# A recurrence of 512 steps on one core: fewer filling matmuls, an earlier tanh and an earlier softmax scaling

## The chip, the cores and the metric

The kernel runs on one core of a Trainium2 chip. The metric is device time in microseconds (us) of one execution. TensorE (PE) multiplies matrices into PSUM, VectorE (DVE), ScalarE (ACT) and GpSimd (POOL) do elementwise work, SyncE (SP) issues transfers. The engines run side by side and wait for each other on semaphores only.

## The reference

A stack of four layers on x, 4 batches of 512 tokens of width 128, each added to its input:

```python
x = x + L0_xcond(layernorm(x), cond, ctx, ...)   # self attention, attention to ctx, gated feed forward
x = x + L0_ffn(layernorm(x), ...)                # causal attention (16 heads of 64, l2 norms), then 8 experts, all used
x = x + L1_xcond(layernorm(x), ctx, cond, ...)   # a recurrence over the 512 tokens
x = x + L1_ffn(layernorm(x), ...)                # 8 experts, each takes its best tokens
```

The third layer sets the length of the program. It is a gated recurrent unit that attends to the 77 context rows at every token:

```python
def step(h, x_t):                                 # h: 4 x 128
    score = einsum('bsh,bh->bs', ctx, h @ W)
    attn = softmax(score); context = einsum('bs,bsh->bh', attn, ctx)
    gx = concat([x_t, context]) @ kernel + bias;  gh = h @ recurrent_kernel
    z = sigmoid(xz + hz); r = sigmoid(xr + hr); cand = tanh(xh + r * hh)
    return z * h + (1 - z) * cand
```

In the second layer a token row depends only on rows before it, so the rows of a token tile (128 tokens) can be finished while the recurrence works on the tile before.

## The kernel before, in words

Up to 1000 us the kernel runs the first layer, and the second one for token tile 0. Then `recurrence` (L1433) runs 512 steps. Beside them, in the idle time of the engines, it runs the second layer for token tiles 1, 2 and 3. Here g stands for that tile, and t for the step.

A step is one chain over all engines, and the next begins when the DVE scan at L2546 has written the new state. PE computes the scores (L2004, and turned once more at L2009), and the state's own products (L2015). DVE takes the maximum (L2515), ACT the exponential (L2182). PE multiplies with the context tables (`gate_products`, L1755, into `ps_r` and `ps_cz`). DVE adds (L2528, L2531), ACT takes tanh (L2185, L2187), and DVE forms the candidate's argument with a scan (L2535, "c_in"), which reads two SBUF tiles. ACT takes tanh (L2189), DVE turns it (L2542), and the scan at L2546, again with two SBUF tiles, gives the next state. The mask matmul (L2001) opens `ps_t` for the next step.

What runs beside is placed by step numbers written down in tables. `STAGES` gives the stage of each part of an attention unit (one pair of heads of one batch), and units start every `PACE[g]` steps, 2 for tiles 1 and 2, and 3 for tile 3. `chunks_at(t, s)` gives the chunk of expert work that is at stage s in step t, one chunk a step, 32 chunks a tile. Every engine has fixed places in a step for this work. On PE it is `after_gates`, behind L1755: `up` (L1771), `down` (L1783), transposes of the probabilities (L1830), and others. One kind of transpose stands in `ahead_of_gates`, before L1755. On ACT it is `after_exp`, behind the exponential, with `square` (L2035), and `after_candidate`, behind the last activation, with `unit_input` (L2030) and `tangent` (L2042). On POOL it is `after_history`, behind two small operations on the new state (L2262, L2266): `argument` (L2198 and L2200, which make the argument of the gelu's tanh out of the square), `qk_norms`, and `scale_probs` (L2234, L2238), which divides the probabilities by their sum.

With these tables 163 of the 512 steps have nothing for PE in `after_gates`, by the count that the function returns. In these PE runs six filling matmuls (`fill_in`, L1750: bf16, 256 columns, into spare columns of `ps_ox`) before the mask matmul. They compute nothing that is used. I call them idle steps here. They are the steps 71 to 76, 181 to 186, 225, 320, 322, 323, 325 to 330, 367 to 378 and 383 to 511.

`scale_probs` waits for two things before it scales: its own reciprocal, and c_in of the same step.

Of the kernel before, what the change touches and what calls it, by code (L numbers as in the profile page):

```python
# [16 lines left out]
P = 128  # L17
# [1459 lines left out]
def recurrence(nc, x_t, score_w, gate_w, h_w, x_w, mask_l, mask_r, h0_t, spare, x_products, later):  # L1477
# [14 lines left out]
    with ExitStack() as ctx:  # L1492
# [159 lines left out]
        def units_at(t, stage):  # L1652

            for g, at in ATTENTION.items():
                n, rest = divmod(t - at - STAGES[PACE[g]][stage], PACE[g])
                if rest == 0 and 0 <= n < U:
                    yield g, n, (g - 1) * U + n
# [27 lines left out]
        def gating_at(t, first):  # L1685

            for at, g in enumerate(GATING):
                if t == GATING[g] + first:
                    yield at, g
# [57 lines left out]
        def _(pe):  # L1747
# [187 lines left out]
            def after_gates(t):  # L1935
                busy = False
                for g, b, n in bulk_at(t):
                    x_rows_of(g, b, n)
                    busy = True
# [6 lines left out]
                for at, norm in norms_at(t, 4):  # L1946
                    if norm[1] != "h":
                        turn_rows(at, norm)
                for g, n, m in units_at(t, "project"):
                    project(g, n, m)  # L1950
                    busy = True
# [21 lines left out]
                for at, g in gating_at(t, 5):  # L1973
                    gate_logits(at, g)
                for at, g in gating_at(t, 8):
                    turn_gates(at, g)
                for at, g in gating_at(t, 9):
                    gate_biases(at, g)
                for g in history_at(t, 0):
                    turn_history(g)  # L1980
                for at, do in ((CHOICE, choice_logits), (CHOICE + 7, turn_choice), (TURN, turn_lists)):
                    if t == at:
                        do()
                return busy

            pe.wait_ge(s_init, n_init)
            for t in range(S):
                if t and not after_gates(t - 1):
                    pe.wait_ge(s_own, t)
                    for i in range(6):  # L1990
                        fill_in(2 * P, ps_ox)
                wait_positive(pe, s_own, t)
# [7 lines left out]
                wait_positive(pe, s_precz, t)  # L2000
                pe.matmul(ps_t, mask_l, mask_r, start=True, stop=False, skip_group_check=True)  # L2001
                pe.wait_ge(s_h, t + 1)
                for b in range(B):
# [20 lines left out]
        def _(act):  # L2024
# [119 lines left out]
            def after_candidate(t):  # L2144
                for g, b, n in bulk_at(t):
                    take_x_rows(g, b, n)
                for g, n, m in chunks_at(t, 2):
                    tangent(g, n, m)
                for g, n, m in chunks_at(t, 0):
                    unit_input(g, n, m)  # L2150
                for g, n, m in units_at(t, "squares"):
                    square_qk(g, n, m)
# [42 lines left out]
        def _(pool):  # L2195
# [35 lines left out]

            def scale_probs(t, g, n, m, j):
                pool.wait_ge(s_aexp, 2 * m + j + 1)
                pool.tensor_tensor(arsum[:, j:j + 1], asum[:, j:j + 1], inverse[:, 0:1], ALU.pow).then_inc(s_art, 1)  # L2234
                pool.wait_ge(s_art, 2 * m + j + 1)
                row = probs[:, j, 0:(g + 1) * P]
                pool.wait_ge(s_cin, t + 1)
                pool.tensor_scalar(row, row, arsum[:, j:j + 1], None, ALU.mult).then_inc(s_apn, 1)  # L2238

            def after_history(t):  # L2240
# [6 lines left out]
                for at, g in gating_at(t, 5):  # L2247
                    shift_rows(at, g)
                for g, n, m in chunks_at(t, 2):
                    argument(g, n, m)  # L2250
                for g, n, m in units_at(t, "sums"):
                    qk_norms(g, n, m)
                for j in range(2):
                    for g, n, m in units_at(t, f"scale{j}"):
                        scale_probs(t, g, n, m, j)
                for at, norm in norms_at(t, 2):
# [775 lines left out]
```

## Time and profile before

| | |
|---|---|
| median of 3 runs (lowest, highest) | 2948.87 us (2942.17, 2949.32) |
| the profiled execution's own time | 2949.32 us |
| its span, first to last instruction | 2947.5 us |
| mean granted TensorE clock | 0.971 of full |
| busy share PE, DVE, ACT, POOL | 86%, 65%, 54%, 34% |

The span is the time between the first and the last instruction of the core, the rest of the execution's time lies around it. A granted clock of 1.00 is the upper of TensorE's two levels (2.4 GHz), and 0.50 the lower (1.2 GHz). A stretch with a value between had some of each. Busy shares are means over stages that have different limits, and PE's waits within a step don't show in them.

### The profile page before, as it was taken

Reading aid. Unit: us, or ns where it says so; the run is one execution under the profiler, and the core shown is the slowest. Engines: PE = TensorE matmul, PEld = TensorE weight load, DVE = VectorE, ACT = ScalarE, POOL = GpSimd, SP = SyncE. Lnnn points to the kernel's source line nnn. Section 1 sums busy time; section 2 is a strip of 40 time slices with the busy share of each in tenths; the row PEclk is TensorE's granted clock in tenths of the full one; section 3 lists DMA queues with packets and bytes.
Section 4 is the critical chain, followed back from the end, with each engine's and each line's share of the span. In section 5 each row is a group of like instructions: output and inputs, shape, how many; then the busy total and the mean of one; then the engine's idle time right before and its main releaser. Section 6 shows DMA issues by size and latency. Waiting matters only on the chain. (4 is left out here: it accounts for less than half of the span.)

```text
span 2947.5 us, 138912 instructions
## 1 busy us (share of the span) xinstructions
PE 2529.2 (86%) x57923; PEld 1728.6 (59%) x57924; DVE 1907.2 (65%) x7220; ACT 1580.4 (54%) x5266; POOL 994.3 (34%) x1992
## 2 busy tenths in 40 slices
PE   7999999987798799888899898999989877777769
PEld 4666666666455465566566565666656655444448
DVE  4666666775452577767677677677767765776553
ACT  4666666633353366666666576666647533333322
POOL 2000000042010166555677455666635411001125
PEclk9999999999897899999999999999999999999989
DMA  4000000000001100001100011000001000000013
GB/s 148 5 5 5 5 7 5 2 12 1 9 19 52 55 14 18 15 20 42 32 15 17 11 35 34 25 13 14 7 7 34 14 19 6 7 7 7 6 47 84
DMA packets 51922, 64.86 MB, mean 22 GB/s; under 512 B 7447, under 2 KB 36580, under 8 KB 51172
## 3 DMA queue, kind: packets, MB, share of 16 engines
q1 hardware_dynamic: 47204, 50.33, 5.6%
q8 instruction: 460, 7.54, 1.0%
q0 software_dynamic: 4096, 5.67, 1.0%
q14 instruction: 162, 1.33, 0.1%
HBM read 46.38 MB, written 9.60 MB: 19 GB/s over the span
## 5 line engine op out<-in xcount | busy, mean ns | idle before, releaser
L2262 POOL TENSOR_TENSOR gru_terms<-gru_states,gru_signs 128x8 f32<-128x8 f32 x512 | 104.0, 203 | 813.3 <-DVE gru_states L2546 706.2
L2182 ACT ACTIVATE gru_p_t<-gru_ps_tc,gru_negmax 128x12 f32<-128x12 f32 x512 | 138.8, 271 | 374.6 <-DVE gru_negmax L2515 356.1
L2004 PE MATMUL gru_ps_sr<-score_w,gru_states 128*32 128x78 f32 x4096 | 175.8, 243 | 147.4 <-DVE gru_states L2546 145.3
L2185 ACT ACTIVATE gru_th_r<-gru_pre_r 128x32 f32<-128x32 f32 x512 | 119.4, 233 | 294.7 <-DVE gru_pre_r L2528 294.4
L1755 PE MATMUL gru_ps_sr<-ctx_gate_w,gru_p_t 128*4 128x34 f32 x12288 | 189.4, 195 | 102.1 <-ACT gru_p_t L2182 102.0
L2238 POOL TENSOR_SCALAR bg_probs<-bg_probs,bg_arsum 128x256 f32<-128x256 f32 (+2 forms) x192 | 240.9, 1255 | 82.9 <-DVE gru_c_in L2535 76.9
L1755 PE MATMUL gru_ps_tc<-ctx_gate_w,gru_p_t 128*4 128x64 f32 x12288 | 267.2, 220 | 0.2
L371 ACT ACTIVATE self_probs<-self_sc,self_negmax 128x512 f32<-128x512 f32 x256 | 174.4, 685 | 167.0 <-DVE self_negmax L428 167.0
L1755 PEld LDWEIGHTS gru_ps_sr<-ctx_gate_w,gru_p_t 128*4 128x4 f32 x12288 | 120.2, 86 | 234.9 <-ACT gru_p_t L2182 227.4
L2015 PE MATMUL gru_ps_ox<-late,gru_states 128*4 128x128 f32 x4096 | 218.9, 272 | 0.5 <-ACT late L2117 0.5
L2515 DVE TENSOR_REDUCE gru_negmax<-gru_ps_sr 128x1 f32<-128x77 f32 x512 | 120.0, 234 | 138.8 <-PE gru_ps_sr L2004 132.5
L2535 DVE TENSOR_TENSOR_SCAN gru_c_in<-gru_th_r,gru_own 128x64 f32<-128x64 f32 x512 | 149.6, 292 | 60.8 <-ACT gru_th_r L2185 6.6
L428 DVE TENSOR_REDUCE self_negmax<-self_sc 128x1 f32<-128x512 f32 x256 | 167.3, 685 | 29.4 <-PE self_sc L264 29.4
L1755 PEld LDWEIGHTS gru_ps_tc<-ctx_gate_w,gru_p_t 128*4 128x4 f32 x12288 | 185.5, 86 | 0.6 <-issue 0.5
L2004 PEld LDWEIGHTS gru_ps_sr<-score_w,gru_states 128*32 128x32 f32 x4096 | 80.3, 107 | 178.8 <-DVE gru_states L2546 166.7
L2525 DVE RECIPROCAL gru_rtotal<-gru_ps_sr 128x1 f32<-128x1 f32 x512 | 86.2, 168 | 151.1 <-PE gru_ps_sr L1755 147.6
L211 POOL TENSOR_SCALAR self_n_var<-self_n_mv 128x4 f32<-128x4 f32 x4 | 1.8, 438 | 526.5 <-DVE self_n_mv L457 526.5
L2009 PE MATMUL gru_ps_tc<-gru_states,score_w 128*32 128x4 f32 x12288 | 178.6, 173 | 0.0
L2542 DVE STREAM_TRANSPOSE gru_terms<-gru_cand 128x32 f32<-128x32 f32 x512 | 113.9, 223 | 94.5 <-ACT gru_cand L2189 94.5
L2009 PEld LDWEIGHTS gru_ps_tc<-gru_states,score_w 128*32 128x32 f32 x12288 | 166.7, 112 | 0.0
L2189 ACT ACTIVATE gru_cand<-gru_c_in 128x32 f32<-128x32 f32 x512 | 118.6, 232 | 86.1 <-DVE gru_c_in L2535 86.1
L289 PEld LDWEIGHTS self_ot<-self_probs_t,self_v_sb 128*64 128x64 f32 x2048 | 109.6, 136 | 77.9 <-ACT self_probs_t L376 72.2
(420 smaller groups left out, 6714.2 us busy)
## 6 DMA issues: line engine op xcount, KB each, us to landing
bg_w<-in_moe_w SPq DMA_DIRECT2D x48, 256.0 KB, 2.9
bg_wa<-in_wqkv SPq DMA_DIRECT2D x24, 192.0 KB, 2.3
moe_w<-in_moe_w SPq DMA_DIRECT2D x16, 256.0 KB, 3.6
best_w_sb<-in_ec_w SPq DMA_DIRECT2D x16, 256.0 KB
x_products<-late SPq DMA_DIRECT2D x16, 240.0 KB, 2.4
late<-x_products SPq DMA_DIRECT2D x240, 16.0 KB
cross_scratch<-ctab_raw SPq DMA_DIRECT2D x16, 154.0 KB
cross_outs<-cross_scratch POOLq DMA_DIRECT2D x4, 576.0 KB, 6.0
```

What stands on the lines that cost most here:

```text
L371: act.activation(probs[:, u % 4, 0:keys(u // 2)], sc[u % 4][:, 0:keys(u // 2)], ACT.Exp, bias=negmax[:, u:u + 1], accum_out=total[:, u:u + ...
L428: dve.tensor_reduce(negmax[:, u:u + 1], sc[u % 4][:, 0:keys(u // 2)], axis=AX.X, op=ALU.max, negate=True).then_inc(s_max, 1)
L1755: last = pe.matmul(bank[32 * c:32 * c + B, 0:hi - lo], p_t[:, B * k:B * k + B], gate_w[:, k, GATE_ALL * c + lo:GATE_ALL * c + hi], start=k ...
L2004: last = pe.matmul(ps_s[32 * b:32 * b + 32, :], state(t)[:, b:b + 1].broadcast_to([P, 32]), score_w[:, b, 0:CTX + 1], start=True, stop=Tru ...
L2009: last = pe.matmul(ps_t[32 * b:32 * b + 32, B * k:B * k + B], score_w[:, b, 32 * k:32 * k + 32], state(t), start=False, stop=True, tile_po ...
L2015: last = pe.matmul(ps_own[32 * c:32 * c + B, :], state(t), h_w[:, c, :], start=from_rows(t), stop=True, tile_position=(0, 32 * c), skip_gr ...
L2182: act.activation(p_t[:], ps_t, ACT.Exp, bias=negmax[:, 0:1]).then_inc(s_exp, 1)
L2185: act.activation(th_r[:, 1:64:2], pre_r[:], ACT.Tanh, scale=0.5).then_inc(s_thr, 1)
L2189: act.activation(cand[:], c_in[:, 1:64:2], ACT.Tanh).then_inc(s_cand, 1)
L2238: pool.tensor_scalar(row, row, arsum[:, j:j + 1], None, ALU.mult).then_inc(s_apn, 1)
L2515: dve.tensor_reduce(negmax[:], ps_s[:, 0:CTX], axis=AX.X, op=ALU.max, negate=True).then_inc(s_max, 1)
L2535: dve.tensor_tensor_scan(c_in[:], th_r[:], own[:, 192:256], 0.0, ALU.mult, ALU.add).then_inc(s_cin, 1)
```

## The change

There are three edits, all in `recurrence`.

- The filling matmuls. `after_gates` now also counts turned rows, gate logits, turned gates, gate biases, turned history and the choice as work, so 11 steps fewer are idle, and step 0 becomes one. In an idle step PE runs two filling matmuls where it ran six. They go into spare columns of `ps_sr`, and stand behind the mask matmul, ahead of the wait for the new state.
- The chunks of the experts. `argument` (POOL) and `tangent` (ACT) move from stage 2 to stage 1, which is the stage of `square`. Within a step ACT now runs `unit_input` first and `tangent` behind it. `hidden` (DVE, L2277), which reads the tanh, stays at stage 3.
- `scale_probs` no longer waits for c_in.

```diff
@@ after_gates (PE)
                     if norm[1] != "h":
                         turn_rows(at, norm)
+                        busy = True
...
                 for at, g in gating_at(t, 5):
                     gate_logits(at, g)
+                    busy = True
                 for at, g in gating_at(t, 8):
                     turn_gates(at, g)
+                    busy = True
                 for at, g in gating_at(t, 9):
                     gate_biases(at, g)
+                    busy = True
                 for g in history_at(t, 0):
                     turn_history(g)
+                    busy = True
...
                         do()
+                        busy = True
                 return busy
 
             pe.wait_ge(s_init, n_init)
             for t in range(S):
-                if t and not after_gates(t - 1):
-                    pe.wait_ge(s_own, t)
-                    for i in range(6):
-                        fill_in(2 * P, ps_ox)
+                busy = t and after_gates(t - 1)
                 wait_positive(pe, s_own, t)
...
                 pe.matmul(ps_t, mask_l, mask_r, start=True, stop=False, skip_group_check=True)
+                if not busy:
+                    for i in range(2):
+                        fill_in(2 * P, ps_sr)
                 pe.wait_ge(s_h, t + 1)
@@ after_candidate (ACT)
-                for g, n, m in chunks_at(t, 2):
-                    tangent(g, n, m)
                 for g, n, m in chunks_at(t, 0):
                     unit_input(g, n, m)
+                for g, n, m in chunks_at(t, 1):
+                    tangent(g, n, m)
@@ scale_probs, after_history (POOL)
-            def scale_probs(t, g, n, m, j):
+            def scale_probs(g, n, m, j):
...
                 row = probs[:, j, 0:(g + 1) * P]
-                pool.wait_ge(s_cin, t + 1)
                 pool.tensor_scalar(row, row, arsum[:, j:j + 1], None, ALU.mult).then_inc(s_apn, 1)
...
-                for g, n, m in chunks_at(t, 2):
+                for g, n, m in chunks_at(t, 1):
                     argument(g, n, m)
...
-                        scale_probs(t, g, n, m, j)
+                        scale_probs(g, n, m, j)
```

On PE, an idle step near the end of the recurrence, before (L1755 the products with the context tables, L1750 the filling matmuls, L2001 the mask, L2004 the next step's scores):

```order
L1755 MATMUL gru_ps_sr<-ctx_gate_w,gru_p_t 4x34 x12
L1755 MATMUL gru_ps_tc<-ctx_gate_w,gru_p_t 4x64 x12
L1750 MATMUL gru_ps_ox<-gru_fill 128x256 x6
L2001 MATMUL gru_ps_tc<-b_mask_r,b_mask_l 128x12
L2004 MATMUL gru_ps_sr<-score_w,gru_states 32x78 x4
L2009 MATMUL gru_ps_tc<-gru_states,score_w 32x4 x12
```

The same place on PE now (L2004 is now the mask, L2010 the scores, L2015 their turned form):

```order
L1755 MATMUL gru_ps_sr<-ctx_gate_w,gru_p_t 4x34 x12
L1755 MATMUL gru_ps_tc<-ctx_gate_w,gru_p_t 4x64 x12
L2004 MATMUL gru_ps_tc<-b_mask_r,b_mask_l 128x12
L1750 MATMUL gru_ps_sr<-gru_fill 128x256 x2
L2010 MATMUL gru_ps_sr<-score_w,gru_states 32x78 x4
L2015 MATMUL gru_ps_tc<-gru_states,score_w 32x4 x12
```

Four of the six filling matmuls are gone, the other two stand between the mask and the scores.

On ACT, one step of the experts, before (L2182 the exponential, L2035 `square`, L2185 to L2191 the step's own tanh and factors, L2042 `tangent`, L2030 `unit_input`):

```order
L2182 ACTIVATE gru_p_t<-gru_ps_tc,gru_negmax 128x12
L2035 ACTIVATE bg_sq<-bg_u 128x512
L2185 ACTIVATE gru_th_r<-gru_pre_r 128x32
L2187 ACTIVATE gru_th_z<-gru_own 128x32
L2189 ACTIVATE gru_cand<-gru_c_in 128x32
L2191 ACTIVATE gru_factors<-gru_th_z_t 128x4
L2042 ACTIVATE gru_bg_turn<-bg_sq 128x512
L2030 ACTIVATE bg_u<-gru_bg_in,bg_b1 128x512
```

The same step on ACT now (L2188 the exponential, L2041 `square`, L2036 `unit_input`, L2048 `tangent`):

```order
L2188 ACTIVATE gru_p_t<-gru_ps_tc,gru_negmax 128x12
L2041 ACTIVATE bg_sq<-bg_u 128x512
L2191 ACTIVATE gru_th_r<-gru_pre_r 128x32
L2193 ACTIVATE gru_th_z<-gru_own 128x32
L2195 ACTIVATE gru_cand<-gru_c_in 128x32
L2197 ACTIVATE gru_factors<-gru_th_z_t 128x4
L2036 ACTIVATE bg_u<-gru_bg_in,bg_b1 128x512
L2048 ACTIVATE gru_bg_turn<-bg_sq 128x512
```

The two last ones have changed places, and the tanh is now that of the square taken in the same step. POOL's two operations between them keep their place behind L2262 and L2266, but are now those of this step's square as well.

## Rows read from the trace of the kernel before

**Rows 1.** Busy time by stretch, the last one; us, then PE, PEld, DVE, ACT, POOL.

```profile
2342.28:2825.63 483.35, 349.49 (x13778) 238.45 (x13778) 308.46 (x1439) 159.39 (x751) 58.86 (x310) 0.99 0.03 8
```

**Rows 2.** Groups by line, filling matmuls: count, busy us, mean ns, idle before.

```profile
L1750 PE MATMUL gru_ps_ox<-gru_fill 128*128 128x256 bf16 x978 | 136.6, 276 | 0.0
```

**Rows 3.** Timeline of an idle step: start, us, engine, line, count, idle before.

```profile
2785.85 0.34 PE L2004 MATMUL gru_ps_sr<-score_w,gru_states 128*32 128x78 f32 x8 [0.71 <-DVE gru_states L2546]
...
2787.51 0.83 PE L1750 MATMUL gru_ps_ox<-gru_fill 128*128 128x256 bf16 x6
...
2788.92 0.18 DVE L2546 TENSOR_TENSOR_SCAN gru_states<-gru_factors,gru_terms 128x12 f32<-128x12 f32 x1
```

**Rows 4.** Busy time by stretch, single steps: us, engines, granted clock, DMA share.

```profile
1242.71:1246.01 3.30, 2.06 (x91) 1.39 (x91) 1.95 (x10) 1.19 (x6) 0.33 (x2) 1.00 0.04 10
1661.30:1664.60 3.30, 2.06 (x91) 1.39 (x91) 1.95 (x10) 1.19 (x6) 0.33 (x2) 0.97 0.04 11
1664.60:1668.52 3.92, 3.65 (x95) 2.39 (x95) 2.24 (x12) 1.06 (x5) 0.33 (x2) 0.59 0.04 12
...
1841.74:1845.82 4.08, 4.02 (x94) 2.67 (x94) 2.79 (x10) 1.94 (x9) 3.64 (x6) 0.56 0.02 4
```

**Rows 5.** Timeline of PE in the second step of rows 4.

```profile
1663.01 0.49 PE L1852 MATMUL gru_bg_out<-bg_wo,bg_o 128*128 128x128 f32 x2
```

**Rows 6.** Timeline, two places where POOL and a DVE scan overlap.

```profile
2008.68 1.57 POOL L2238 TENSOR_SCALAR bg_probs<-bg_probs,bg_arsum 128x512 f32<-128x512 f32 x1 [0.78 <-DVE gru_c_in L2535]
...
2008.78 0.63 DVE L2546 TENSOR_TENSOR_SCAN gru_states<-gru_factors,gru_terms 128x12 f32<-128x12 f32 x1
...
2327.43 1.27 POOL L2200 TENSOR_TENSOR bg_sq<-bg_sq,bg_u 128x512 f32<-128x512 f32 x1
...
2328.51 0.34 DVE L2535 TENSOR_TENSOR_SCAN gru_c_in<-gru_th_r,gru_own 128x64 f32<-128x64 f32 x1
```

**Rows 7.** Timeline of a step of the experts.

```profile
1748.92 0.62 POOL L2198 TENSOR_SCALAR bg_sq<-bg_sq 128x512 f32<-128x512 f32 x1
...
1749.62 1.28 POOL L2200 TENSOR_TENSOR bg_sq<-bg_sq,bg_u 128x512 f32<-128x512 f32 x1
1749.74 0.62 ACT L2035 ACTIVATE bg_sq<-bg_u 128x512 f32<-128x512 f32 x1
...
1751.10 0.29 DVE L2535 TENSOR_TENSOR_SCAN gru_c_in<-gru_th_r,gru_own 128x64 f32<-128x64 f32 x1
...
1751.94 0.18 DVE L2546 TENSOR_TENSOR_SCAN gru_states<-gru_factors,gru_terms 128x12 f32<-128x12 f32 x1
...
1752.58 0.34 PE L2004 MATMUL gru_ps_sr<-score_w,gru_states 128*32 128x78 f32 x8
```

**Rows 8.** Timeline of a step of attention, tile 1.

```profile
1102.52 0.56 POOL L2234 TENSOR_TENSOR bg_arsum<-bg_asum,bg_inverse 128x1 f32<-128x1 f32 x1 [0.54 <-ACT bg_probs L2099]
...
1103.31 0.29 DVE L2535 TENSOR_TENSOR_SCAN gru_c_in<-gru_th_r,gru_own 128x64 f32<-128x64 f32 x1
...
1104.15 0.18 DVE L2546 TENSOR_TENSOR_SCAN gru_states<-gru_factors,gru_terms 128x12 f32<-128x12 f32 x1
...
1104.64 0.34 PE L2004 MATMUL gru_ps_sr<-score_w,gru_states 128*32 128x78 f32 x8
```

**Rows 9.** Timeline of two steps of attention, tile 3.

```profile
2059.72 0.56 POOL L2234 TENSOR_TENSOR bg_arsum<-bg_asum,bg_inverse 128x1 f32<-128x1 f32 x1 [0.63 <-ACT bg_probs L2099]
...
2060.30 0.29 DVE L2535 TENSOR_TENSOR_SCAN gru_c_in<-gru_th_r,gru_own 128x64 f32<-128x64 f32 x1
...
2061.15 0.34 DVE L2546 TENSOR_TENSOR_SCAN gru_states<-gru_factors,gru_terms 128x12 f32<-128x12 f32 x1
...
2066.63 0.54 POOL L2234 TENSOR_TENSOR bg_arsum<-bg_asum,bg_inverse 128x1 f32<-128x1 f32 x1 [1.38 <-ACT bg_probs L2099]
...
2067.98 0.33 DVE L2546 TENSOR_TENSOR_SCAN gru_states<-gru_factors,gru_terms 128x12 f32<-128x12 f32 x1
...
2068.37 0.34 PE L2004 MATMUL gru_ps_sr<-score_w,gru_states 128*32 128x78 f32 x8
```

## The prediction

> **What bounds the kernel now.** I first read the page's slices: TensorE's granted clock is 9 tenths in nearly all, and no engine is full in the second half, so waits bound it. Then the busy time by stretch. The last stretch, 145 steps from 2342.3 us to the end of the recurrence, takes 483 us [rows 1], 3.33 us a step, with PE at 72%. One step of it read as a timeline shows why: scores, maximum, exponential, table products, tanh, c_in and the last scan follow each other, and PE idles 0.71 us before the next scores [rows 3]. The filling matmuls, 978 = 163 x 6 [rows 2], lie in front of that idle time: they end at 2788.34 and the scan at 2789.10 [rows 3]. They are on no path.
>
> The steps with experts are of another kind. There the scan ends at 1752.12 and PE starts the next scores only at 1752.58 [rows 7]. A scan that ended now can be followed by scores 0.05 us later, so PE is late by 0.41 us and bounds the step. Tile 1's attention has such a step too: the scan ends at 1104.33, scores start at 1104.64 [rows 8], cover 0.25 us. In tile 3's attention PE waits for the scan in two of three steps, and the scan itself is slow: 0.34 and 0.33 us where the one in an idle step takes 0.18 [rows 3, 9].
>
> **Edit 1, filling matmuls.** It removes 978 and adds 304 (152 idle steps, two each). Directly that is worth nothing, since both the six and the two end well before the scan. What they do is keep PE at work, and the question is the granted clock, which I therefore read step by step [rows 4]. Over the last stretch, nearly all of it steps with six filling matmuls, PE is busy for 349.49 / 145 = 2.41 us a step, at a clock of 0.99 [rows 1]. The step from 1661.30 has none, only two passes of 128 columns f32 beside the step's own work [rows 5]. PE is busy for 2.06 us, and right behind it the clock falls to the lower level: 3.65 of the next step's 3.92 us are PE work, at 0.59.
>
> The new idle step looks like that one. Six filling matmuls take 0.83 us [rows 3] and one 0.28 [rows 2], so each further one adds 0.11. Four fewer leave 2.41 - 0.44 = 1.97 us of PE, no more than in the step before the fall. And it is not one such step: the longest groups have 58 and 37, with one step between them.
>
> The price of a step at the lower level is 3.92 - 3.30 = 0.62 us [rows 4]. Against this stands the step from 1242.71: the same work to the matmul, 2.06 us busy, and no fall. So it is not sure for a single step. In a long row of them I take it as sure.
>
> Does the clock stay low? It came back in the step from 1664.60, with six filling matmuls and 3.65 us busy, and in the one from 1841.74, with 4.02 us busy (both rows have a clock above 0.50). With two filling matmuls a slow step has 3.65 less four of 0.22 us (0.11 at half the clock), 2.8 of 3.92 us. No row shows a return from so little, so I let it stay low until heavier work comes. That makes some 125 of the last 145 steps and 4 in each of three shorter groups, 137 x 0.62 = 85 us. Ends: 0, if the clock holds, and 160 x 0.62 = 99.
>
> The Trainium skill, "TensorE: Matmul & The Clock Gate", section "Why this matters for your kernels", ties the loss of clock to long idle gaps of PE between bursts of matmuls. This kernel has only short ones, so by that the clock holds and this edit costs nothing. The trace disagrees: in the step before the fall all of PE's idle time together is 3.30 - 2.06 = 1.24 us.
>
> **Edit 3, scaling without waiting for c_in.** This concerns DVE's scans with two SBUF inputs, which stand still while POOL's scaling reads SBUF. POOL starts at 2008.68 and the scan, started at 2008.78, ends at 2009.41, although POOL goes on until 2010.25 [rows 6]. Less its own 0.18 us the scan began 0.54 us after POOL did, with 512 elements. With L2200, which reads two inputs of 512, a scan of 0.29 us ended at 2328.85, so it began 1.13 us after POOL's start. About one ns for each element read; for 256 elements I estimate 0.3 us.
>
> Tile 3, two of three steps. The reciprocal ends at 2060.28, so the scaling starts at 2060.38 and no longer at 2060.77. c_in has started at 2060.30, just before. POOL's reading is over at 2060.92, before the last scan's turn at 2061.15, so this takes 0.18 instead of 0.34: gain 0.16 us [rows 9]. In the other step the reciprocal ends at 2067.17, the reading at 2067.81, the scan's turn is 2067.98: gain 0.15, but PE starts scores at 2068.37, right behind the scan and its own work, and I estimate that this work lets it start only 0.09 earlier. Together 0.25 us x 32 = 8 us gained. Ends: 0 (c_in is hit instead) and 10.
>
> Tiles 1 and 2, one of two steps. The reciprocal ends at 1103.08, scaling starts at 1103.18, c_in's turn is 1103.31 [rows 8]. It waits until about 1103.5, 0.2 us. The cover of 0.25 us takes it. I count 0; uncovered it would be 0.2 x 64 = 13 us. The scaling in the other step did not wait for c_in before.
>
> The Trainium skill, "SBUF — State Buffer", section "Who interferes with whom", lets a GpSimd instruction and a DVE one with two SBUF inputs exclude each other for the whole instruction. By that, c_in in tile 1 would wait until 1104.1, 0.8 us. The trace disagrees: the scan of 2008.78 ended 0.84 us before POOL's instruction did [rows 6].
>
> **Edit 2, the chunks.** The tanh comes a step earlier, but DVE reads it where it did, and PE, which bounds these steps, has the same work: gain 0. The cost is where POOL now runs. The square ends at 1750.36 [rows 7]. L2198 would follow from 1750.44 to 1751.06 and L2200 from 1751.15. c_in starts at 1751.10, just before, and I let it pass. L2200 then starts its reading between 1751.15 and c_in's end, 1751.39, and holds the last scan, whose turn is 1751.94, until 1752.28 to 1752.52. So the state is ready 0.34 to 0.58 us later, at 1752.46 to 1752.70. PE wants it at 1752.53. So 0 to 0.17 us a step, plus up to 0.1 because DVE's work on `hidden` then crowds the maximum. Over 84 steps with `down` that is 0 to 22 us, and in the 12 steps without it, where nothing covers, 4 to 7. I take 13 of 4 to 29. ACT has room: `tangent` waits for L2200 (1752.43) and is over some 0.6 us later, ahead of the next exponential.
>
> **The sum**, on the profiled execution (2949.3 us: span 2947.5 and 1.8 around it; the median of the runs is 0.4 lower): 2949.3 + 85 + 13 - 8 = 3039 us.
>
> **Rivals.**
> - The clock goes up and down: a slow step is denser (2.8 us of PE) than a fast one (2.0), which could bring it back each time. Half of 85, so 2949.3 + 43 + 13 - 8 = 2997 us. For it: in rows 4 the clock came back within the slow step. Against it: with more work than now.
> - The clock holds, and the port costs little: 2949.3 + 4 - 8 = 2945 us, not slower. The place is the idle step, the price 0 instead of 85, and it decides if two filling matmuls are just enough. For it: the step from 1242.71. Against: the one from 1661.30.
> - The clock holds, but the scans are hit at the upper ends: 2949.3 + 29 = 2978, and no gain in tile 3.
> - The lower clock also reaches the first steps of attention and experts behind idle ones, and all 160 steps: 2949.3 + 99 + 20 = 3068.
> - The port is kept for whole instructions. Beside the clock that would add 0.56 us x 32 in tile 1 (0.80 less the cover), some 0.67 x 32 in tile 2, 1.4 x 32 in tile 3: about 3130 us. Rows 6 speak against it.
>
> **How the numbers follow.** Chances in this order: forecast 0.57, up and down 0.18, holds and little 0.12, holds and hit 0.05, reaches further 0.07, whole instructions 0.01. The range of 2985 to 3070 leaves out the third, fourth and last. A change of under 0.3%, 9 us, can't be told from none here. Faster than that needs the third case with the full gain, 0.05; same is the rest of it, 0.07; slower is 0.88.
>
> **What would show it.** The granted clock over the last stretch: about 0.55 with steps of 3.9 us if I am right, 0.75 and an alternation of 3.3 and 3.9 for the first rival, 0.99 and 3.3 for the next two. L2546 in tile 3's attention steps: 0.18 us each. c_in in tiles 1 and 2: near 0.5 us, with the next scores no later. L2546 in expert steps: 0.5 to 0.8 us, the step 3.7 to 3.9. I am wrong if the last stretch stays at 483 us, or if c_in loses against L2200.

## The result and the profile after

The changed kernel takes 3049.8 us (median of 4 runs, 3037.65 to 3051.28), the kernel before on the same chip 2948.0 (4 runs). The ratio is 1.034, with a 95% interval of 1.031 to 1.036. The forecast was 3039 us in a range of 2985 to 3070. The profiled execution took 3035.8 us, its span 3033.6.

Busy time by stretch in the changed kernel (us, then PE, PEld, DVE, ACT and POOL busy, the granted clock, DMA). First the last 145 steps, then three single steps of them and one of the first idle group:

```profile
2357.77:2918.30 560.53, 433.25 (x13295) 261.38 (x13295) 325.94 (x1453) 164.87 (x754) 59.20 (x312) 0.56 0.03 7
2501.33:2504.63 3.30, 1.96 (x91) 1.20 (x91) 1.95 (x10) 1.13 (x6) 0.33 (x2) 1.00 0.00 0
2504.63:2507.93 3.30, 2.99 (x100) 2.59 (x100) 1.95 (x10) 1.02 (x5) 0.33 (x2) 0.91 0.05 13
2675.27:2679.18 3.91, 3.07 (x91) 1.81 (x91) 2.52 (x11) 1.06 (x5) 0.33 (x2) 0.50 0.02 6
1250.44:1254.35 3.91, 3.07 (x91) 1.81 (x91) 2.81 (x15) 1.06 (x5) 0.33 (x2) 0.50 0.04 12
```

The row that answers to [rows 1] has a clock of 0.56 where it was 0.99, and 560.5 us where it was 483.4. An idle step takes 3.91 us at the lower level and 3.30 at the upper. The step from 2504.63 ends at a lower clock than it began with, and none of the 104 steps behind it came back. It is no idle step: in its last part PE runs 24 matmuls of only 8 columns, the logits for the last layer's choice of tokens. The kernel before falls at the same matmuls. It had six filling matmuls in the steps behind them, and its clock was back after 6.8 us.

These matmuls in the changed kernel, then in the kernel before, and there the step that holds most of the fall (columns as above):

```profile
2506.34 4.40 PE L1883 MATMUL gru_bg_pair<-late,h_cols 128*128 128x8 f32 x24
```

```profile
2474.72 3.42 PE L1883 MATMUL gru_bg_pair<-late,h_cols 128*128 128x8 f32 x24
```

```profile
2476.31:2483.34 7.03, 7.03 (x114) 4.91 (x113) 2.21 (x11) 1.06 (x5) 0.33 (x2) 0.54 0.03 9
```

The granted clock in the page's 40 slices, in tenths, and the group of the filling matmuls (count, busy us, mean ns), which answers to [rows 2]:

```profile
PEclk9999999999878899799999899999989775555569
```

```profile
L1750 PE MATMUL gru_ps_sr<-gru_fill 128*128 128x256 bf16 x304 | 87.8, 389 | 0.0
```

One cold idle step as a timeline (start, us, engine, line, count, idle before), beside [rows 3]:

```profile
2675.32 0.49 PE L2010 MATMUL gru_ps_sr<-score_w,gru_states 128*32 128x78 f32 x8 [0.34 <-DVE gru_states L2551]
...
2676.54 0.52 PE L1755 MATMUL gru_ps_sr<-ctx_gate_w,gru_p_t 128*4 128x34 f32 x24
...
2676.85 0.85 PE L1755 MATMUL gru_ps_tc<-ctx_gate_w,gru_p_t 128*4 128x64 f32 x24
...
2678.20 0.16 PE L2004 MATMUL gru_ps_tc<-b_mask_r,b_mask_l 5*128 5x12 bf16 x1 [0.50 <-DVE gru_own L2536]
...
2678.29 0.61 PE L1750 MATMUL gru_ps_sr<-gru_fill 128*128 128x256 bf16 x2
...
2679.00 0.18 DVE L2551 TENSOR_TENSOR_SCAN gru_states<-gru_factors,gru_terms 128x12 f32<-128x12 f32 x1
```

The two filling matmuls end at 2678.90, ahead of the scan's end, and are on no path, as the six were not. The chain is longer because the scores take 0.49 instead of 0.34 us, and the products with the context tables end 2.38 us after the scores' start, where in the step of [rows 3] they ended after 1.73.

Where the recurrence's 92.8 us more went, from the ends of the last scan in both traces (head and tail of the program together lost nothing, they were 6.7 us shorter):

| steps | kind | before | after |
|---|---|---|---|
| 71-75, 181-185, 320-329 | idle | 66.7 | +8.2 |
| 76-79, 186-189, 330-333 | first four of a group of chunks | 42.0 | +11.2 |
| the other chunk steps | experts | | about +4 |
| 222-319 | attention, tile 3 | 350.0 | -6.2 |
| 367-511 | idle, nearly all | 486.1 | +74.4 |

The rest changed by 1 us or less each.

### The profile page after: what moved, and what is told of

Same layout as the page of the kernel before. It is cut to its first block and busy times, and to the rows that moved or that the text cites. A ratio compares the mean times of both kernels' runs of the same rounds, so it can differ in the third digit from the quotient of the medians.

```text
span 3033.6 us, 137372 instructions
## 1 busy us (share of the span) xinstructions
PE 2623.4 (86%) x57249; PEld 1752.5 (58%) x57250; DVE 1961.1 (65%) x7220; ACT 1596.0 (53%) x5266; POOL 999.8 (33%) x1992
## 5 line engine op out<-in xcount | busy, mean ns | idle before, releaser
L2188 ACT ACTIVATE gru_p_t<-gru_ps_tc,gru_negmax 128x12 f32<-128x12 f32 x512 | 138.8, 271 | 374.3 <-DVE gru_negmax L2520 207.0
L1755 PE MATMUL gru_ps_tc<-ctx_gate_w,gru_p_t 128*4 128x64 f32 x12288 | 314.5, 245 | 0.3 <-issue 0.2
L2191 ACT ACTIVATE gru_th_r<-gru_pre_r 128x32 f32<-128x32 f32 x512 | 118.6, 232 | 315.9 <-DVE gru_pre_r L2533 315.6
L2010 PE MATMUL gru_ps_sr<-score_w,gru_states 128*32 128x78 f32 x4096 | 196.8, 270 | 100.4 <-DVE gru_states L2551 99.2
L1755 PE MATMUL gru_ps_sr<-ctx_gate_w,gru_p_t 128*4 128x34 f32 x12288 | 211.3, 208 | 66.9 <-ACT gru_p_t L2188 65.9
L1755 PEld LDWEIGHTS gru_ps_sr<-ctx_gate_w,gru_p_t 128*4 128x4 f32 x12288 | 134.8, 91 | 229.2 <-ACT gru_p_t L2188 221.5
L2021 PE MATMUL gru_ps_ox<-late,gru_states 128*4 128x128 f32 x4096 | 244.6, 308 | 1.4 <-ACT late L2123 1.4
L1755 PEld LDWEIGHTS gru_ps_tc<-ctx_gate_w,gru_p_t 128*4 128x4 f32 x12288 | 222.3, 97 | 0.8 <-issue 0.7
L2540 DVE TENSOR_TENSOR_SCAN gru_c_in<-gru_th_r,gru_own 128x64 f32<-128x64 f32 x512 | 170.3, 333 | 57.9 <-ACT gru_th_r L2191 4.6
L2015 PE MATMUL gru_ps_tc<-gru_states,score_w 128*32 128x4 f32 x12288 | 201.0, 180 | 0.1
L2015 PEld LDWEIGHTS gru_ps_tc<-gru_states,score_w 128*32 128x32 f32 x12288 | 198.2, 127 | 0.2 <-issue 0.2
L2010 PEld LDWEIGHTS gru_ps_sr<-score_w,gru_states 128*32 128x32 f32 x4096 | 86.9, 116 | 185.4 <-DVE gru_states L2551 175.3
L2526 DVE TENSOR_TENSOR gru_own<-gru_ps_ox,late 128x128 f32<-128x128 f32 x480 | 137.3, 286 | 51.1 <-PE gru_ps_ox L2021 49.5
```

What stands on the lines that cost most here:

```text
L1755: last = pe.matmul(bank[32 * c:32 * c + B, 0:hi - lo], p_t[:, B * k:B * k + B], gate_w[:, k, GATE_ALL * c + lo:GATE_ALL * c + hi], start=k ...
L2010: last = pe.matmul(ps_s[32 * b:32 * b + 32, :], state(t)[:, b:b + 1].broadcast_to([P, 32]), score_w[:, b, 0:CTX + 1], start=True, stop=Tru ...
L2015: last = pe.matmul(ps_t[32 * b:32 * b + 32, B * k:B * k + B], score_w[:, b, 32 * k:32 * k + 32], state(t), start=False, stop=True, tile_po ...
L2021: last = pe.matmul(ps_own[32 * c:32 * c + B, :], state(t), h_w[:, c, :], start=from_rows(t), stop=True, tile_position=(0, 32 * c), skip_gr ...
L2188: act.activation(p_t[:], ps_t, ACT.Exp, bias=negmax[:, 0:1]).then_inc(s_exp, 1)
L2191: act.activation(th_r[:, 1:64:2], pre_r[:], ACT.Tanh, scale=0.5).then_inc(s_thr, 1)
```

## The experiments

Each ratio is to runs of the kernel before on the same chip. Medians of before in the groups of runs lay between 2946.8 and 2949.7 us, single runs between 2938.7 and 2959.0.

### One edit at a time

The first edit alone, that is the longer list of busy steps and two filling matmuls at the new place:

```diff
-                if t and not after_gates(t - 1):
-                    pe.wait_ge(s_own, t)
-                    for i in range(6):
-                        fill_in(2 * P, ps_ox)
+                busy = t and after_gates(t - 1)
...
+                if not busy:
+                    for i in range(2):
+                        fill_in(2 * P, ps_sr)
```

> The kernel before with the first edit alone: two filling matmuls behind the mask product instead of six, and the longer list of steps that count as busy. Theory (the clock carries the loss): the last stretch runs at the lower level, 3.91 us a step where the kernel before takes 3.30, and the time is 3040 to 3055 us. Rival A (the chunks' new places take away the clock, or hold up the scans for most of the loss): the clock holds in the last stretch, and the time is within 10 us of 2948. Rival B (both are needed): in between, 2970 to 3020.

Measured 3034.4 us, ratio 1.0288 (1.0273 to 1.0304), so +85. In its profile the recurrence is 90.8 us longer, 75.8 of it in steps 367 to 511; head and tail of the program are 6 us shorter there, which is within what they vary by (12 and 8 us over all profiles). The theory's mechanism holds, the number fell 6 us below its range, because that range was taken from the time of all three edits.

The changed kernel with six filling matmuls:

```diff
-                    for i in range(2):
+                    for i in range(6):
                         fill_in(2 * P, ps_sr)
```

> The changed kernel with six filling matmuls instead of two at their new place behind the mask product; the other edits stay. Theory (the number of filling matmuls decides, not their place): full clock and 3.30 us a step in the last stretch, and 2944 to 2952 us, that is the time before with the small effects of the two other edits. Rival A (the place costs): in an idle step of the changed kernel at full clock the mask product starts 2.26 us and the scan ends 3.25 us after the scores, and six filling matmuls take 0.83, so they end only some 0.1 us ahead of the scan; if they reach past it by 0.1 us in 152 steps, 2960 us. Rival B (the clock is lost through the other edits): about 3050 us.

Measured 2954.6 us, ratio 1.0014 (1.0004 to 1.0023). The last 145 steps:

```profile
2346.99:2834.48 487.49, 356.82 (x13819) 237.82 (x13819) 311.64 (x1452) 160.30 (x754) 58.95 (x312) 0.98 0.03 8
```

Of 102 us, 96 come back with four matmuls a step, at a place on which nothing else changed. That is 2.6 us above the theory's range. The trace shows single falls in steps 415 and 474, each right behind a step that lost its filling matmuls because it now counts as busy (0.6 to 1.1 us a slow step). I take them as part of it, without a run that has them alone. The starts of the groups of chunks, which a section below treats, cost more here too.

The third edit alone:

```diff
                 row = probs[:, j, 0:(g + 1) * P]
-                pool.wait_ge(s_cin, t + 1)
```

> The kernel before with the third edit alone: the scaling of the attention rows no longer waits for c_in. Theory: tile 3's attention steps gain 6 us (the scan under the scaling takes 0.19 instead of 0.34 us), tiles 1 and 2 stay as they are, so 2942 us, ratio 0.998. Rival A (c_in, held for 0.2 us in tiles 1 and 2, is not covered): 2942 + 13 = 2955 us. Rival B (the gain of 6 us in the profile of the changed kernel comes from the other edits): 2948 us.

Measured 2938.6 us, ratio 0.9966 (0.9952 to 0.9980): faster, by 10 us with an interval of 6 to 14. The profiled execution was the slowest of the five, 5.8 us below the profiled one of before, so a profile shows only that much of the 10. In it steps 222 to 319 are 6.7 us shorter, steps 0 to 63 and 112 to 180 together unchanged to 0.1. The groups of DVE's scans in about half of tile 3's attention (count, busy us, mean ns), first of this kernel, then of the changed one:

```profile
L2534 DVE TENSOR_TENSOR_SCAN gru_c_in<-gru_th_r,gru_own 128x64 f32<-128x64 f32 x53 | 15.5, 292 | 5.6
L2545 DVE TENSOR_TENSOR_SCAN gru_states<-gru_factors,gru_terms 128x12 f32<-128x12 f32 x53 | 9.7, 183 | 2.0 <-ACT gru_factors L2191 0.2
```

```profile
L2540 DVE TENSOR_TENSOR_SCAN gru_c_in<-gru_th_r,gru_own 128x64 f32<-128x64 f32 x51 | 15.3, 300 | 5.4
L2551 DVE TENSOR_TENSOR_SCAN gru_states<-gru_factors,gru_terms 128x12 f32<-128x12 f32 x51 | 9.3, 183 | 1.9 <-ACT gru_factors L2197 0.2
```

The state's scan takes 183 ns on average where two of three had 330 to 340 [rows 9], and c_in is not hit there.

The second edit alone:

```diff
-                for g, n, m in chunks_at(t, 2):
-                    tangent(g, n, m)
                 for g, n, m in chunks_at(t, 0):
                     unit_input(g, n, m)
+                for g, n, m in chunks_at(t, 1):
+                    tangent(g, n, m)
...
-                for g, n, m in chunks_at(t, 2):
+                for g, n, m in chunks_at(t, 1):
                     argument(g, n, m)
```

> The kernel before with the second edit alone: argument and tangent of a chunk one step earlier. Theory from the trace of the changed kernel (the last scan is held in every step with an expert chunk, PE's own work covers it, and only single steps in which POOL comes ahead of c_in lose 0.8 to 1 us): plus 2 to 6 us, 2950 to 2954. The predicted term was plus 13: 2961. Rival (the two first steps of each group of chunks lose some 1 us each because PE ran at the lower clock there): with six filling matmuls that loss is gone, and the time is 2948, no difference.

Measured 2953.9 us, ratio 1.0019 (1.0010 to 1.0029), +5.1; the recurrence is 4.8 us longer. The theory of 2 to 6 holds, and the rival falls: the group starts lose even at full clock. All three lose the same 1.4 us, and 0.7 of it in one step, here from a timeline of that kernel (step 78):

```profile
1279.72 0.19 DVE L2327 TENSOR_REDUCE bg_gsum<-bg_expd 128x4 f32<-128x32 f32 x1 [0.98 <-ACT bg_expd L2067]
...
1280.36 1.26 POOL L2200 TENSOR_TENSOR bg_sq<-bg_sq,bg_u 128x512 f32<-128x512 f32 x1
...
1280.77 1.01 DVE L2535 TENSOR_TENSOR_SCAN gru_c_in<-gru_th_r,gru_own 128x64 f32<-128x64 f32 x1
...
1281.69 0.18 DVE L2540 STREAM_TRANSPOSE gru_th_z_t<-gru_th_z 128x32 f32<-128x32 f32 x1
```

DVE did a piece of the gates' softmax first (L2327), so c_in came 0.41 us behind POOL's instruction and not ahead of it. It took 1.01 us where an undisturbed one takes 0.29. Less its own 0.29 it began at 1281.49, 1.13 us after POOL did, just what [rows 6] gave for this instruction. The Trainium skill, "SBUF — State Buffer", section "Who interferes with whom", says that issue order decides which engine blocks; this step shows one order, the steady chunk step further down the other. That the lock lasts for the whole instruction the trace again contradicts: POOL's went on until 1281.62.

### How many filling matmuls

Four kernels differ from the one before in one number, at the old place and with the old list of idle steps (the others have 3, 4 and 0 in place of 2):

```diff
-                    for i in range(6):
+                    for i in range(2):
                         fill_in(2 * P, ps_ox)
```

> The kernel before with two filling matmuls instead of six at their old place, and nothing else changed: the steps that count as busy are those of before. Theory (the number decides): the last stretch runs at the lower level with steps of 3.9 us for most of it, 3025 to 3050 us. Rival A (the clock falls only because the fillers were also taken from single steps, or because they moved behind the mask product): the clock holds, 2945 to 2955 us.

> The kernel before with three filling matmuls instead of six at their old place. PE is then busy for 2.41 less three times 0.11, 2.08 us of an idle step of 3.30. Theory (what matters is how long PE works in a step, and the step that was followed by a fall had 2.06 us): the clock falls here too, more rarely or later than with two, 2990 to 3040 us. Rival (a steep edge between two and three): it holds, 2950 us.

> The kernel before with four filling matmuls instead of six at their old place, PE busy for 2.41 less 0.22, 2.19 us of an idle step of 3.30. Theory: the clock holds in nearly all of the last stretch, since no step with more than 2.1 us of PE work was followed by a fall in the kernel before; 2948 to 2960 us. Rival (each filler carries its share): a third to a half of the loss, 2975 to 2990 us.

> The kernel before with no filling matmul at all. Theory (there are two levels only, and with two filling matmuls the last stretch is at the lower one already): 3.9 us steps as with two, 3027 to 3040 us. Rival (each filler carries a share of the clock): well above that, 3060 us or more, or with falls in the attention steps too.

| filling matmuls | place | median, us | ratio, interval | clock of the last 145 steps |
|---|---|---|---|---|
| 0 | old | 3043.6 | 1.0314 (1.0291, 1.0337) | 0.52 |
| 2 | old | 3027.1 | 1.0263 (1.0230, 1.0296) | 0.59 |
| 3 | old | 2953.8 | 1.0011 (0.9992, 1.0029) | 0.97 |
| 4 | old | 2949.6 | 1.0002 (0.9985, 1.0019) | 0.98 |
| 6 (before) | old | 2949.7 | 1 | 0.99 |

The medians for none and two are of two runs each. The first theory, that the number decides, held: place and list have little part in the 85 us, some 8 of them (77 at the old place). But three matmuls did not cost the 40 to 90 us that I expected, the rival with a steep edge was right. With four the theory held, but not for its reason, as the kernel before has a fall behind a step with 3.00 us of PE work, the one ahead of the row from 2476.31. With none the time is only 16 us above that with two, 4 above what I expected, and two levels explain nearly all.

Rows by stretch, of the kernel with three (the whole last stretch, a step at full clock, a slow step, the last slow one of that fall, and the step behind it):

```profile
2341.77:2830.66 488.89, 319.38 (x13453) 202.91 (x13453) 311.94 (x1452) 160.54 (x754) 59.19 (x312) 0.97 0.03 8
2738.03:2741.32 3.29, 2.07 (x92) 1.30 (x92) 1.94 (x9) 1.02 (x5) 0.33 (x2) 1.00 0.01 2
2576.27:2580.19 3.92, 3.25 (x92) 1.97 (x92) 2.53 (x12) 1.06 (x5) 0.33 (x2) 0.50 0.02 4
2588.02:2591.94 3.92, 3.23 (x92) 1.96 (x92) 2.53 (x11) 1.06 (x5) 0.33 (x2) 0.60 0.05 12
2591.94:2595.24 3.30, 2.07 (x92) 1.30 (x92) 2.30 (x10) 1.02 (x5) 0.33 (x2) 1.00 0.06 15
```

And of the kernel with two at the old place (the last stretch, three steps in a row):

```profile
2347.01:2899.74 552.73, 419.52 (x13313) 255.42 (x13313) 325.02 (x1453) 164.98 (x754) 59.12 (x312) 0.59 0.03 7
2528.57:2531.88 3.31, 1.96 (x91) 1.20 (x91) 2.37 (x12) 1.02 (x5) 0.33 (x2) 1.00 0.00 0
2531.88:2535.18 3.30, 1.96 (x91) 1.20 (x91) 2.37 (x11) 1.02 (x5) 0.33 (x2) 1.00 0.02 5
2535.18:2538.90 3.72, 2.60 (x91) 1.58 (x91) 2.40 (x10) 1.06 (x5) 0.34 (x2) 0.62 0.03 7
```

With two, steps of 1.96 us of PE work ran at full clock until the fall in the step from 2535.18, and it stayed. With three there was such a fall too, in the step from 2572.74, and it ended with the step from 2588.02. (A second one began at 2478.5, beside the matmuls of 8 columns.)

The same at the new place, the changed kernel with three:

```diff
-                    for i in range(2):
+                    for i in range(3):
                         fill_in(2 * P, ps_sr)
```

> The changed kernel with three filling matmuls instead of two at their new place; all else as in the changed kernel. At the old place three kept the clock (2954 us) and two did not (3027), though the profile showed PE busy for 2.07 us in a step with three there, and for 1.96 to 2.14 us in the full-speed steps of the changed kernel with two. Theory (the number of filling matmuls decides, and the edge lies between two and three at both places): steps of 3.30 us in nearly all of the last stretch, 2955 to 2970 us, a little above the changed kernel with six (2955), since single falls last longer. Rival (at the new place, behind the mask product and after a pause of 0.5 us, three are not enough): 3040 us or more, or 2980 to 3020 with an alternation.

Measured 2962.9 us, ratio 1.0045 (1.0028 to 1.0062). The theory holds: one more matmul in an idle step takes back some 86 of 102 us. The last stretch is at 0.92 here, with seven falls of 3 to 20 us:

```profile
2350.72:2847.70 496.98, 331.42 (x13426) 209.30 (x13426) 313.44 (x1452) 160.92 (x754) 59.20 (x312) 0.92 0.03 8
```

### Why all three cost more than their sum

One by one the edits gave +85, +5 and -10, and together +102.

> The changed kernel once more. Its median was 3050 us but its profiled execution took 3036, and the three edits alone give +85, +5 and -10 us, together 22 less than the +102 of all three. Theory (the 22 us are the first steps of chunks at the lower clock, where POOL's argument comes ahead of c_in, and the part of the last stretch that came back to full clock in the profiled execution by chance): a profiled execution near 3050 us spends steps 379 to 395, which ran at 3.3 us, at 3.91, and the rest of the stretches as before. Rival (something outside the recurrence, in its head or tail, is slower by 10 us or more): the sum over the 512 steps stays at 1918 us.

Measured 3042.2 us, ratio 1.0319 (1.0288 to 1.0351), from 3037.1 to 3049.9 us. The profiled execution's recurrence is 100.9 us longer than that of before, 8.1 more than in the first profile; the rival, which had it at the same length, falls. The theory got less than half: steps 379 to 395 took 2.7 us more than in the first profile and not 8. The whole last stretch gave 4.8 of the 8.1 us, and the starts of the three groups of chunks 1.2: steps 186 to 189 took 4.2 us more, but steps 76 to 79 took 15.4 us where they had taken 18.9. These group starts are one thing that the sum leaves out. Four steps from the start of the second group of chunks, first in the kernel with the chunks' edit alone, then in this execution, then in the kernel without filling matmuls, whose chunks stand where they did before (there also the start of the third group):

```profile
1691.76:1707.17 15.41, 11.71 (x376) 6.94 (x376) 10.35 (x45) 9.61 (x32) 8.09 (x15) 1.00 0.02 4
```

```profile
1688.20:1707.77 19.57, 16.75 (x374) 9.99 (x375) 11.42 (x46) 9.27 (x31) 8.02 (x15) 0.68 0.01 3
```

```profile
1690.40:1705.85 15.45, 13.31 (x376) 7.88 (x376) 9.02 (x44) 8.96 (x30) 6.15 (x13) 0.87 0.01 3
2214.36:2232.05 17.69, 16.80 (x376) 10.03 (x376) 9.09 (x44) 9.06 (x30) 6.15 (x13) 0.65 0.01 3
```

The kernel before takes 14.0 us for them. The chunks alone make it 15.4, the lower clock alone up to 17.7 (it depends on how much of the four it covers), and both 18.9 to 19.6, or again 15.4 where the clock is back before they begin. At the lower clock POOL's argument comes ahead of c_in in two or three of the four steps instead of one, and c_in takes 1.0 us each time. In the two profiles of the changed kernel the three group starts cost 11.2 and 12.4 us together, the edits alone 4.2 (chunks) and 1.9 (filling matmuls). That is 5 to 6 of the 12 to 22 us. Not all of it comes from the order of POOL and c_in. The kernel without filling matmuls lost 5.0 us at its group starts to the lower clock alone, and against that only 2 to 3 us are left; the others are a lower clock that reaches further into the chunks than it did with the first edit alone. The rest of the 12 to 22 us may be how long each execution stays at full clock between steps 367 and 407, and the varying head and tail of the program. Of the changed kernel's first 12 executions nine took 3046.5 to 3051.3 us and three 3032.1 to 3037.7. I did not separate these further, and leave it open.

If c_in loses time because POOL comes ahead of it, POOL could be made to wait:

```diff
             def argument(t, g, n, m):
                 pool.wait_ge(s_bsq, m + 1)
+                pool.wait_ge(s_cin, t + 1)
```

> The changed kernel with one wait added: POOL's argument of an expert chunk starts only when c_in of its step is done. Theory (the three edits together cost more than one by one, since at the lower clock the first steps of a group of chunks bring POOL's argument ahead of c_in, which then stands for 1 us; two of three groups lost 4.9 or 5.5 us in each profile): with the wait each group start costs 1.5 to 3 us, and the time is 3036 to 3044 us, some 5 to 8 below the changed kernel. Rival A (the wait only shifts the hold onto the last scan): 3046 to 3050 us, as the changed kernel. Rival B (it hurts, since the argument now always ends later and the last scan is held by the whole of it in 96 steps): 3060 us or more.

Measured 3116.2 us, ratio 1.0551 (1.0533 to 1.0570), 66 to 74 us worse than the changed kernel. Rival B's direction was right, its reason wrong. The last scan is held by 0.08 us only (L2552, 0.26 us). The end of a steady chunk step and the start of the next, from its timeline:

```profile
1787.46 0.62 POOL L2205 TENSOR_SCALAR bg_sq<-bg_sq 128x512 f32<-128x512 f32 x1 [2.24 <-DVE gru_c_in L2541]
...
1787.85 0.26 DVE L2552 TENSOR_TENSOR_SCAN gru_states<-gru_factors,gru_terms 128x12 f32<-128x12 f32 x1
...
1788.16 1.27 POOL L2207 TENSOR_TENSOR bg_sq<-bg_sq,bg_u 128x512 f32<-128x512 f32 x1
...
1789.47 0.60 ACT L2048 ACTIVATE gru_bg_out<-bg_sq 128x512 f32<-128x512 f32 x1 [1.17 <-DVE bg_hid L2283]
1790.00 0.25 ACT L2188 ACTIVATE gru_p_t<-gru_ps_tc,gru_negmax 128x12 f32<-128x12 f32 x1
...
1790.31 0.37 PE L1755 MATMUL gru_ps_sr<-ctx_gate_w,gru_p_t 128*4 128x34 f32 x24 [1.04 <-ACT gru_p_t L2188]
```

POOL's second instruction now ends at 1789.43. ACT's tangent waits for it and starts at 1789.47. (The row names a DVE instruction that ended at the same moment; by the code `tangent` waits for the argument.) The step's exponential, whose maximum was ready at 1789.14, stands behind the tangent in ACT's queue until 1790.00, and PE is idle for 1.04 us. A chunk step takes 4.50 us and not 3.70. The Trainium skill, "TensorE: Matmul & The Clock Gate", section "Architectural detail: the array is 16× 32×32, not 1× 128×128", calls ACT's queue strictly first in, first out, and these rows agree: the exponential had 0.86 us to pass and did not.

### A faster version

The third edit alone is it, with a second try on top: ACT's first two normalisations of a norm move behind the candidate.

```diff
                 for at, norm in norms_at(t, 3):
-                    normalise(at, norm, 0)
-                    normalise(at, norm, 1)
...
                 for at, norm in norms_at(t, 3):
+                    normalise(at, norm, 0)
+                    normalise(at, norm, 1)
                     normalise(at, norm, 2)
```

> The kernel before with the third edit, and with ACT's first two normalisations of a norm moved from ahead of its tanh to behind its candidate in the same step. In the trace of before ACT waits 1.08 us for POOL's shift in the step from 1832.84, its tanh waits behind that and the step takes 5.0 us; four steps are of this kind (4.8 to 5.3 us). Theory: the four steps lose that wait, 4 x 1.2 = 5 us, so some 2934 us, ratio 0.995. Rival (the four normalisations in a row then hold the next step's exponential by as much): 2939 us, as the third edit alone.

Measured 2939.8 us, ratio 0.9963 (0.9950 to 0.9976), the same as the third edit alone. Steps 226 and 234 went from 4.85 and 5.21 to 3.94 us each, but of the four in question step 116 gave its 1.2 us back, and more, in steps 117 to 119 (1.0, 1.4 and 0.6 us longer). The stall moved with the work. Eight more steps, 75, 185, 329 and others, became 0.3 us longer each, since the next exponential stands behind the four normalisations, as the rival had it. I would keep the third edit alone.

## Why the prediction was right in its main term, and where it was not

**The clock.** I had 0.62 us a slow step, 137 steps, 85 us, and no return. The runs: 3.91 - 3.30 = 0.61 us, 124 slow steps in the last stretch ("some 125"), and +85 us for the edit alone. That this is the forecast to the microsecond is luck: its recurrence lost 90.8 us, and the short groups, for which I had 12 slow steps and 7.4 us, lost 10.8 us in their idle steps and 2.0 in the first steps of chunks behind them. The rivals with a clock that holds or alternates fell with the first row shown here. The working under it was weaker than the number. I compared PE's busy time, 1.97 us in the new idle step against 2.06 in the step ahead of a fall. With three matmuls an idle step shows 2.07 us, as little as that one, and the clock holds for nearly the whole stretch. So the comparison would have had the clock fall there too, and my expectation of 2990 to 3040 us, which rests on it, missed. In the changed kernel seven steps of 2.14 us or more (from 2418.90) stayed at full clock, and five of 1.96 (from 2445.67) were followed by a fall, so the idle steps keep an order. Beyond them PE's busy time tells nothing: the kernel before fell in matmuls of 8 columns with PE busy without a gap (the row from 2476.31). How near the edge two matmuls were I could not tell, and that they lay beyond it was in part luck. I also had 2.8 us of PE work in a slow step; it is 3.07, since the two matmuls take 0.61 us at the new place. In the kernel with three, slow steps of 3.25 us came back. "Stays low" was right, with no margin that I had shown.

The Trainium skill, "TensorE: Matmul & The Clock Gate", section "Why this matters for your kernels", was set aside in the prediction, since it ties the loss to long idle gaps. The runs agree with setting it aside. In the step from 2675.27 PE waits 0.34 and 0.50 us and nowhere else (3.91 - 3.07 = 0.84), and the clock stays at 0.50 for the rest of the recurrence.

**The scaling.** Forecast -8 us in tile 3. Measured -6.2 us in the changed kernel and -6.7 in the edit's own profile; by medians -10, with 6 to 14. In tiles 1 and 2 the forecast was a c_in of about 0.5 us with no later scores. A step of tile 1 (compare [rows 8]):

```profile
1131.28 0.93 POOL L2243 TENSOR_SCALAR bg_probs<-bg_probs,bg_arsum 128x256 f32<-128x256 f32 x1
...
1131.40 0.49 DVE L2540 TENSOR_TENSOR_SCAN gru_c_in<-gru_th_r,gru_own 128x64 f32<-128x64 f32 x1
...
1132.45 0.18 DVE L2551 TENSOR_TENSOR_SCAN gru_states<-gru_factors,gru_terms 128x12 f32<-128x12 f32 x1
...
1132.63 0.18 PE L2004 MATMUL gru_ps_tc<-b_mask_r,b_mask_l 5*128 5x12 bf16 x1
...
1132.74 0.34 PE L2010 MATMUL gru_ps_sr<-score_w,gru_states 128*32 128x78 f32 x8
```

c_in is 0.2 us late and PE still comes later than the state. Steps 0 to 63 took 226.5 us where they took 226.0, and steps 112 to 180, with tile 2, 268.4 where they took 268.6. Over all steps c_in takes 0.38 us on average in tile 1 and 0.42 in tile 2, and took 0.29 before.

**The chunks.** Forecast +13, of 4 to 29; measured +5. This is the term that was mis-sized. A steady chunk step (compare [rows 7]):

```profile
1767.73 0.29 DVE L2540 TENSOR_TENSOR_SCAN gru_c_in<-gru_th_r,gru_own 128x64 f32<-128x64 f32 x1
1767.79 1.29 POOL L2206 TENSOR_TENSOR bg_sq<-bg_sq,bg_u 128x512 f32<-128x512 f32 x1
...
1768.13 1.05 PE L1783 MATMUL gru_bg_pair<-bg_w,bg_hid 128*128 128x128 f32 x8
...
1768.58 0.55 DVE L2551 TENSOR_TENSOR_SCAN gru_states<-gru_factors,gru_terms 128x12 f32<-128x12 f32 x1
...
1769.22 0.34 PE L2010 MATMUL gru_ps_sr<-score_w,gru_states 128*32 128x78 f32 x8
```

Up to here the steps of the forecast are all there: c_in passes by 0.06 us, the last scan waits and takes 0.55 us. But PE's `down` ends at 1769.18, after the scan at 1769.13, so the cover of 0.41 us took the 0.37 us whole, and `hidden` did not crowd the maximum. I had set 0 to 0.17 and up to 0.1 us on 84 steps; with the edit alone they cost 2 us in all. The 12 steps without `down` cost 4.2 us, inside my 4 to 7, but not as I wrote it. I let c_in pass everywhere, and named as a sign of error that it might lose against L2200. In each group's third step it does, by 0.4 us, because of the gates' softmax.

**The sum.** I added the terms. With the lower clock the group starts cost 5 to 6 us more than the parts, which no term held, and the chunks' own term was too high by 8. These two nearly cancel, and that is luck. The fourth rival, at 0.07, did let the lower clock reach the first steps of experts, and there it was right in part: in the changed kernel's first profile steps 77 and 331 took 6.70 us each, at 0.50. The measured 3050 and 3042 us lie 11 and 3 above the forecast.

## What to carry to other kernels

Work that is there only to keep PE busy can't be priced by its place off the path. Take it away in steps and look at the granted clock by stretch: here three matmuls in a step were nearly as good as six, and two cost 3%. A wait that seems to protect a port can cost more than the port, as the one on c_in did in tile 3, and a wait put in for the same reason can cost far more through the queue behind it, as on ACT. Where two edits meet in the same steps, the one that slows an engine can turn round the order on which the other relies, so look at those steps before adding.

## What the runs showed of the hardware that I had not expected

The edge is sharp and differs little with the place: from three to two matmuls the time rose by 73 us at the old place and by 79 to 87 at the new one, from six to three by 4 and 8, and from two to none by 16. The return depends on the filling matmuls as well. The 24 matmuls of 8 columns bring a fall in nearly every kernel, at them or within 1.1 us behind them, and there the clock was low for 3.4 to 10.2 us in the five kernels with six filling matmuls, 17.1 with four, 10.2 and 20.5 with three (old and new place), 30.7 with two at the old place and 430 with two at the new one, in the changed kernel and in the first edit alone. In the second profile of the changed kernel the long fall began 3 us ahead of them. In the kernel before the clock fell there while PE, by the profile, was busy without a gap. POOL's two-input instruction of 512 elements lets a DVE scan begin 1.13 to 1.16 us after its own start, in three kernels, though it runs for 1.26 to 1.29.
